# Moving a router's work one score group ahead in a fused patch, attention and expert kernel

## The chip, the core and the metric

The kernel runs on one core of one Trainium2 chip. The time is device microseconds of one execution; the median of the runs of each kernel is compared.

## The reference, cut to what matters

16 images give 36 patch tokens each; with 128 text tokens that makes L = 164 rows of width 128 per image. Behind the tokens come one attention (8 heads, top 25 of 164 keys) and one layer of 64 experts (6 per token) with 2 shared ones.

```python
attn = jnp.einsum('bhle,bhse->bhls', Q, K) / scale
k = min(int(FACTOR * math.log(L)), L)          # 25
topv, top_idx = jax.lax.top_k(attn, k)
sm = jax.nn.softmax(topv, axis=-1)
attn_w = jnp.zeros_like(attn).at[bi, hi, li, top_idx].set(sm)
...
logits = x @ Wr
probs = jax.nn.softmax(logits, axis=-1)
top_w, top_i = jax.lax.top_k(probs, K)         # K = 6
top_w = top_w / jnp.sum(top_w, axis=-1, keepdims=True)
gate = jnp.zeros((N, E)).at[jnp.arange(N)[:, None], top_i].set(top_w)
for e in range(E):
    routed = routed + _swiglu_ffn(x, Wg[e], Wu[e], Wd[e]) * gate[:, e:e + 1]
```

## The kernel before

**Stages.** The first 419 us hold the tokens and a loop over 8 pairs of images (i = 0 to 7), the experts follow to about 715 us, then the sums over each token's six results. Every engine has a program of its own; each is written out by hand, in order, and they meet only in semaphores. The chip never reorders work between groups, so the place of a call in `body` is its place in the engine's queue.

**A pair** has 21 tiles of 128 score rows, in 7 groups of 3 (g = 0 to 6). Every engine's `body(i, first, last)` runs over g. Pairs 0 to 2 are written out, pairs 3 to 6 are a loop on the chip, pair 7 is written out (`last`). `has(i, 2)` means that pair i - 2 exists.

**One score group through the engines.** TensorE makes the scores of group g + 2 (`score_group`, L540 to L547), ScalarE copies them (L816). VectorE finds the 25 largest of each row: four rounds of MAX8 (L1106, L1124, L1139) and MATCH_REPLACE8 (L1118, L1135, L1151), so its first instruction of a group is L1106. ScalarE then sums the kept exponentials (`sum_kept`, L821 to L827), POOL forms the shift (`shifts`, L1005), ScalarE marks what is kept (L830) and takes all exponentials (L837), and POOL multiplies the two (`probabilities`, L1012). TensorE transposes the product two groups later (`prob_transposes`, L557 and L558, both write `b_pt`), ScalarE copies it (L846), and TensorE multiplies it with V (`attend`, L577).

**The router of pair i - 2** is spread over the groups of pair i (pair 7 also holds that of pair 6, from its own lines):

| step | engine, line | place before |
|---|---|---|
| projection to 64 logits | TensorE L1475 (`router.project`) | g 0, behind transposes and scores |
| copy of the logits | ScalarE L1435 (`take_logits`) | g 0, behind the score copy |
| choice: 6 largest | VectorE L1505, L1507 (`choose`) | g 1, behind the first MAX8 |
| pick: marks them | VectorE L1516 (`pick`) | g 1, second round |
| their sum | ScalarE L1441 to L1447 (`sums`) | end of g 1 |
| masks and their running sum | POOL L1529 to L1536 (`marks`) | g 1, behind L1012 |
| rank of each token at its expert | TensorE L1483, L1484 (`rank`) | g 2, behind transposes and scores |
| exponentials, record | ScalarE L1452, L1458 | end of g 2 |
| ranks read | VectorE L1545 (`ranks`) | g 2, in front of the last replacement |
| gates | POOL L1553 to L1556 (`gates`) | g 2 |
| places | POOL L1566, L1568 (`places`) | g 3 |
| 18 scatters of token rows | POOL L1410 (`scatter`) | g 3 of pair i to g 1 of pair i + 1 |

POOL also spreads q (L989) in groups 4 and 6, takes the router's deviation (L1369 to L1376) in group 5 and adds to the base (L1396) in group 6. Where the 18 scatters stand is set by tables: `EARLIER` gives those between the shift and the multiplication of a group, `IN_FRONT` those in front of the shift; the `LAST_` tables are for pair 7. Behind the loop POOL sends 18 scatters from `rec_b` (pair 6) and 18 of pair 7; the experts' first loads wait for all of them.

Of the kernel before, what the change touches and what calls it, by code (L numbers as in the profile page):

```python
# [41 lines left out]
EARLIER = {3: (0, 2), 4: (2, 4), 5: (4, 7), 6: (8, 10), 0: (10, 13), 1: (15, 18)}  # L42
IN_FRONT = {6: (7, 8), 1: (13, 15)}
LAST_EARLIER = {3: (0, 1), 0: (10, 13), 1: (15, 18)}
LAST_FRONT = {1: (13, 15)}
LAST_BEHIND = {3: (1, 3), 4: (3, 18)}
# [260 lines left out]
def attention(nc, es, sb, bank, a, out, v):  # L307
# [5 lines left out]
    with ExitStack() as local:  # L313
# [136 lines left out]
        with nc.Block() as block:  # L450
# [37 lines left out]
            def _(pe):  # L488
# [107 lines left out]
                def body(i, first, last):  # L596
                    for g in range(GROUPS):
                        G = GROUPS * i + g
                        if g == 6 and last:
                            router.project(pe, i - 1, b_q)  # L600
                        if not (first and g < 2):
                            prob_transposes((g - 2) % GROUPS, G - 2)
# [4 lines left out]
                        if g == 0 and has(i, 2):  # L607
                            if isinstance(i, int):
                                pe.wait_ge(r_in, 112)
                                pe.sem_inc(marker, 1)  # L610
                            router.project(pe, i - 2, b_q)
# [15 lines left out]
                        if first and g < 2:  # L627
                            tok.project(pe, 1, b_scores[2], 3 * g, 3 * g + 3)
                        if g == 1 and isinstance(i, int) and i == 1:
                            pe.wait_ge(tok.r_ready, 4)  # L630
                            tok.turn(pe, 0, b_q)
# [7 lines left out]
                        if g == 2 and has(i, 2):  # L639
                            router.rank(pe, i - 2, b_q)  # L640
# [102 lines left out]
            def _(act):  # L743
# [105 lines left out]
                def body(i, first, last):  # L849
                    for g in range(GROUPS):  # L850
# [7 lines left out]
                        if g == 6 and last:  # L858
                            router.take_logits(act, i - 1, b_q)
                        if not (first and g < 2):  # L860
                            take_pt(i if g >= 2 else i - 1, (g - 2) % GROUPS, G - 2)
# [7 lines left out]
                        if g == 0 and has(i, 2):  # L869
                            router.take_logits(act, i - 2, b_q)  # L870
# [99 lines left out]
            def _(po):  # L970
# [44 lines left out]
                def body(i, first, last):  # L1015
                    for g in range(GROUPS):
                        G = GROUPS * i + g
                        back = 2 if g >= 3 else 3
                        if g == 3 and has(i, 2):
# [12 lines left out]
                        if g == 2 and has(i, 2):  # L1032
# [9 lines left out]
                        if g == 2 and has(i, 2):  # L1042
# [35 lines left out]
            def _(ve):  # L1078
# [14 lines left out]
                def body(i, first, last):  # L1093
                    link = Chain(ve, chain)
                    ve.sem_clear(chain)
                    for g in range(GROUPS):
# [10 lines left out]
                        if g == 1 and has(i, 2):  # L1107
                            if isinstance(i, int):
                                ve.wait_ge(r_in, 112)
                                ve.sem_inc(marker, 1)  # L1110
                            router.choose(ve, i - 2)
# [9 lines left out]
                        for rnd in range(1, 3):  # L1121
# [3 lines left out]
                            if g == 1 and rnd == 1 and has(i, 2):  # L1125
# [14 lines left out]
                        if g == 2 and has(i, 2):  # L1140
# [914 lines left out]
```

## Time and profile before

| | before |
|---|---|
| median of 3 runs | 762.96 us (761.48 to 766.79) |
| profiled execution, whole time | 764.58 us |
| span of its profile | 762.7 us |
| busy: PE, DVE, ACT, POOL | 486.6, 594.7, 440.2, 505.4 us |
| share of the chain that ended last | POOL 23%, issue 19%, PE 12%, DVE 8% |
| costliest line | L1705 POOL scatters of the experts, 179.9 us |
| second | L1410 POOL scatters of the router, 126 instructions, 124.0 us |

PE is TensorE, DVE VectorE, ACT ScalarE. The busy shares are averages over stages with different limits: in the loop over pairs DVE is the busiest, behind it POOL. "Idle before" in brackets is the time for which the engine did nothing ahead of an instruction, and what ended it; it is put down to the releaser that came last.

### The profile page before, as it was taken

The numbers are of one execution on the slowest core, as the hardware profiler recorded it, in microseconds if no ns is written. First come the engines' busy times: TensorE is split into PE (matmuls) and PEld (weight loads), VectorE is DVE, ScalarE is ACT, GpSimd is POOL, SyncE is SP. The second block draws the span as 40 slices with busy tenths as digits, with TensorE's granted clock in tenths as the row PEclk, the third lists the DMA queues.
The fourth block names the chain that finished last, engine by engine and source line by source line (L and its number), as shares of the span: only waits on it lengthen the run. The fifth ranks groups of instructions, "written<-read, shape, count | busy, mean of one in ns | idle before, by whom it ended". The sixth has DMA issues, their size and how long they took to land.

```text
span 762.7 us, 16649 instructions
## 1 busy us (share of the span) xinstructions
PE 486.6 (64%) x3100; PEld 397.5 (52%) x3101; DVE 594.7 (78%) x3063; ACT 440.2 (58%) x1466; POOL 505.4 (66%) x633
## 2 busy tenths in 40 slices
PE   4866656657557565666557474787787777777270
PEld 4644545545436444544445253676676667666150
DVE  3899999999999999999997252866766576656187
ACT  2478987787777778777776411544554445444010
POOL 3325344786886868868775772767777777777453
PEclk9968987877686877777765587989999989999776
DMA  9930091010110100101001723444454444443474
GB/s 290 214 65 1 4 413 41 21 47 16 43 38 16 36 28 31 40 19 42 28 32 50 288 71 85 128 124 135 124 145 128 121 127 142 128 121 93 142 235 148
DMA packets 57946, 76.25 MB, mean 100 GB/s; under 512 B 10705, under 2 KB 48146, under 8 KB 57010
## 3 DMA queue, kind: packets, MB, share of 16 engines
q1 hardware_dynamic: 42162, 49.31, 22.7%
q0 software_dynamic: 12096, 24.37, 9.5%
q10 hardware_dynamic: 3648, 2.14, 0.9%
q8 instruction: 12, 0.20, 0.1%
q14 instruction: 28, 0.23, 0.1%
HBM read 43.76 MB, written 32.01 MB: 99 GB/s over the span
## 4 chain that ended last, share of the span: by engine, by line
POOL 23%; issue 19%; PE 12%; DVE 8%; DMA 5%; ACT 4%; ACTq 4%; DVEq 2%; SPq 1%; POOLq 1%
POOL dispatch L1410 11%; POOL results L1705 4%; ACTq L1677 3%; POOL arena L1012 3%; DMA results<-arena,dest 3%; POOL w_d L989 2%; DVE arena L1972 2%; PE b_pt L1740 2%; ACT arena L1781 2%; PE b_x L1730 1%; DMA arena<-dispatch 1%; PE b_scores L1730 1%; PE b_scores L547 1%; DVE arena L1135 1%; DVEq L1677 1%
## 5 line engine op out<-in xcount | busy, mean ns | idle before, releaser
L1705 POOL DMA_INDIRECT results<-arena,dest x186 | 179.9, 967 | 70.9 <-issue 48.7
L1410 POOL DMA_INDIRECT dispatch<-rec,rows_i x126 | 124.0, 984 | 36.8 <-issue 35.6
L557 PE MATMUL b_pt<-mats,arena 128*82 128x128 f32 x168 | 56.1, 351 | 129.3 <-POOL arena L1012 126.7
L557 PEld LDWEIGHTS b_pt<-mats,arena 128*82 128x82 f32 x168 | 25.1, 149 | 151.8 <-issue 147.7
L1135 DVE MATCH_REPLACE8 arena<-arena 128x164 f32<-128x164 f32 x336 | 101.6, 311 | 0.0
L1834 DVE SCALAR_TENSOR_TENSOR arena<-arena,before 128x64 f32<-128x64 f32 x186 | 40.8, 228 | 71.9 <-issue 45.2
L1012 POOL TENSOR_TENSOR arena<-arena 128x492 f32<-128x492 f32 x53 | 65.3, 1232 | 42.0 <-ACT arena L837 41.4
L1781 ACT ACTIVATE arena<-b_pt,arena 128x128 f32<-128x128 f32 x124 | 38.7, 363 | 93.7 <-PE b_pt L1740 34.3
L1124 DVE MAX8 arena<-arena 128x8 f32<-128x164 f32 x336 | 87.2, 313 | 0.0
L1730 PE MATMUL b_scores<-arena 128*128 128x128 f32 x496 | 69.6, 286 | 13.5 <-DVE arena L1818 9.7
L846 ACT ACTIVATE w_d<-b_pt 82x768 f32<-82x768 f32 x56 | 44.7, 798 | 49.2 <-PE b_pt L558 49.2
L1730 PEld LDWEIGHTS b_scores<-arena 128*128 128x128 f32 x496 | 63.3, 200 | 15.8 <-issue 12.0
L1740 PE MATMUL b_pt<-w_d,arena 128*128 x248 | 45.8, 313 | 36.6 <-DVE arena L1823 23.3
L1818 DVE COPY arena<-w_gu 128x256 f32 x186 | 58.4, 316 | 3.4 <-issue 0.3
L837 ACT ACTIVATE arena<-arena,shift 128x164 f32<-128x164 f32 x168 | 59.7, 419 | 1.2 <-POOL shift L1005 0.7
L1740 PEld LDWEIGHTS b_pt<-w_d,arena 128*128 128x128 f32 x248 | 36.8, 213 | 43.9 <-issue 43.1
L558 PE MATMUL b_pt<-mats,arena 128*82 128x128 f32 x168 | 56.8, 354 | 0.0
L824 ACT ACTIVATE kept<-arena,neg_max 128x25 f32<-128x25 f32 x168 | 51.1, 306 | 1.8
L1151 DVE MATCH_REPLACE8 arena<-arena 128x164 f32<-128x164 f32 x168 | 51.4, 311 | 0.0
L1118 DVE MATCH_REPLACE8 arena<-arena 128x164 f32<-128x164 f32 x168 | 50.8, 311 | 0.0
L1106 DVE MAX8 arena<-arena 128x8 f32<-128x164 f32 x168 | 43.8, 315 | 5.7 <-POOL arena L1012 2.2
L1139 DVE MAX8 arena<-arena 128x8 f32<-128x164 f32 x168 | 43.7, 313 | 0.0
(297 smaller groups left out, 1375.2 us busy)
## 6 DMA issues: line engine op xcount, KB each, us to landing
arena<-dispatch SPq DMA_DIRECT2D x186, 96.5 KB
w_gu<-in_w_gu SPq DMA_DIRECT2D x6, 1408.0 KB, 14.3
dispatch<-zeros SPq DMA_DIRECT2D x1, 6176.0 KB, 32.0
arena<-results SPq DMA_DIRECT2D x8, 768.0 KB
w_d<-in_w_d SPq DMA_DIRECT2D x5, 704.0 KB, 9.2
results<-arena,dest POOLq DMA_INDIRECT x186
dispatch<-rec,rows_i POOLq DMA_INDIRECT x126, 2.4
arena<-results SPq DMA_DIRECT2D x8, 216.0 KB
```

The source lines that it names most:

```text
L557: pe.transpose(b_pt[0:HK, 0, t, :], pr[:, 0:HK], ident[:, :])
L558: last = pe.transpose(b_pt[0:HK, 1, t, :], pr[:, HK:L], ident[:, :])
L837: act.activation(e_all[:, slot(g), t, :], scores[:, slot(g), t, :], ACT.Exp, bias=shift[:, slot(g), t:t + 1]).then_inc(ea_ready, 1)
L1012: po.tensor_tensor(e_all[:, slot(g), :, :], e_all[:, slot(g), :, :], work[:, slot(g), :, :], ALU.mult).then_inc(p_ready, 1)
L1124: seen[t] = link(ve.max(top[:, s, t, 8 * rnd:8 * rnd + 8], work[:, s, t, :]))
L1135: seen[t] = link(ve.match_replace(work[:, s, t, :], top[:, s, t, 8 * rnd:8 * rnd + 8], work[:, s, t, :], MARK))
L1410: po.indirect_dma_start(self.dispatch, bass.IndirectOffsetOnAxis(rows[0:m, t, k:k + 1], 0), rec[0:m, t, :], None).then_inc(sent, 16)
L1705: po.indirect_dma_start(results, bass.IndirectOffsetOnAxis(dest[:, j, t:t + 1], 0), y[:, j, t, :], None).then_inc(stored[j], 16)
L1730: last = pe.matmul(b_gu[j % 3][:, half, t, :], w_now[:, j % 3, t, half * D:(half + 1) * D], xT[:, j, t, :], start=True, stop=True)
L1740: last = pe.matmul(b_y[j % 3][:, t, :], hid[:, j, t, :], w_d[:, bass.ds(e[t], 1), :].rearrange("p a n -> p (a n)"), start=True, stop=True)
L1781: act.activation(y[:, j, t, :], b_y[j % 3][:, t, :], ACT.Copy, scale=rec[:, j, t, bass.ds(D + e[t], 1)]).then_inc(y_ready, 1)
L1818: ve.tensor_copy(w_now[:, j % 3, t, :], w_gu[:, bass.ds(e[t], 1), :].rearrange("p a n -> p (a n)")).then_inc(w_ready, 1)
```

## The change

Tables and calls move; no instruction is added or taken away. In pair i the projection now stands first in TensorE's group 0, the copy of the logits ahead of the copy of the transposes, the choice and the pick in VectorE's group 0 (second and third round), the masks in POOL's group 0, the rank matmuls and the reading of the ranks in group 1, the gates in group 1, the places in group 2. The scatters begin in group 2 of pair i and end in group 0 of pair i + 1. Scatters by group, those in front of the shift first:

| group | 0 | 1 | 2 | 3 | 4 | 5 | 6 |
|---|---|---|---|---|---|---|---|
| before | 3 | 2 + 3 | 0 | 2 | 2 | 3 | 1 + 2 |
| now | 2 + 2 | 0 | 2 | 3 | 3 | 2 | 1 + 3 |

```diff
-EARLIER = {3: (0, 2), 4: (2, 4), 5: (4, 7), 6: (8, 10), 0: (10, 13), 1: (15, 18)}
-IN_FRONT = {6: (7, 8), 1: (13, 15)}
+EARLIER = {2: (0, 2), 3: (2, 5), 4: (5, 8), 5: (8, 10), 6: (11, 14), 0: (16, 18)}
+IN_FRONT = {6: (10, 11), 0: (14, 16)}
...
@@ tensor
+                        if g == 0 and has(i, 2):
...
+                            router.project(pe, i - 2, b_q)
                         if not (first and g < 2):
                             prob_transposes((g - 2) % GROUPS, G - 2)
                         if g + 2 < GROUPS:
                             score_group(i, g + 2, G + 2)
                         elif not last:
                             score_group(i + 1, g + 2 - GROUPS, G + 2)
-                        if g == 0 and has(i, 2):
...
-                            router.project(pe, i - 2, b_q)
...
+                        if g == 1 and has(i, 2):
+                            router.rank(pe, i - 2, b_q)
...
-                        if g == 2 and has(i, 2):
-                            router.rank(pe, i - 2, b_q)
@@ scalar
+                        if g == 0 and has(i, 2):
+                            router.take_logits(act, i - 2, b_q)
                         if not (first and g < 2):
                             take_pt(i if g >= 2 else i - 1, (g - 2) % GROUPS, G - 2)
...
+                        if g == 0 and has(i, 2):
+                            router.sums(act, i - 2)
                         if g == 1 and has(i, 2):
-                            router.sums(act, i - 2)
-                        if g == 2 and has(i, 2):
                             router.exponentials(act, i - 2)
@@ gpsimd
-                        back = 2 if g >= 3 else 3
-                        if g == 3 and has(i, 2):
+                        back = 2 if g >= 2 else 3
+                        if g == 2 and has(i, 2):
                             router.places(po, i - 2, router.rows_i, i - 2)
...
+                        if g == 0 and has(i, 2):
+                            router.marks(po, i - 2)
                         if g == 1 and has(i, 2):
-                            router.marks(po, i - 2)
-                        if g == 2 and has(i, 2):
                             router.gates(po, i - 2, router.rec, i - 2)
@@ vector
-                        if g == 1 and has(i, 2):
...
-                            router.choose(ve, i - 2)
...
+                            if g == 0 and rnd == 1 and has(i, 2):
...
+                                router.choose(ve, i - 2)
+                            if g == 0 and rnd == 2 and has(i, 2):
                                 router.pick(ve, i - 2)
...
-                        if g == 2 and has(i, 2):
+                        if g == 1 and has(i, 2):
                             router.ranks(ve, i - 2, b_q)
```

POOL's queue at the start of pair 7, before (from group 0's shift to the masks; L1410 is a scatter, xN how many follow each other):

```order
L1005 TENSOR_TENSOR shift<-neg_max,log_total 128x3
L1410 DMA dispatch<-rec,rows_i 176128x193 x3
L1012 TENSOR_TENSOR arena<-arena 128x492
L1410 DMA dispatch<-rec,rows_i 176128x193 x2
L1005 TENSOR_TENSOR shift<-neg_max,log_total 128x3
L1410 DMA dispatch<-rec,rows_i 176128x193 x3
L1012 TENSOR_TENSOR arena<-arena 128x492
L1529 TENSOR_SCALAR mask<-taken 128x128
```

The same place in the changed kernel:

```order
L1410 DMA dispatch<-rec,rows_i 176128x193 x2
L1005 TENSOR_TENSOR shift<-neg_max,log_total 128x3
L1410 DMA dispatch<-rec,rows_i 176128x193 x2
L1012 TENSOR_TENSOR arena<-arena 128x492
L1529 TENSOR_SCALAR mask<-taken 128x128
```

The masks stand behind the first multiplication of the pair instead of the second; four scatters stand ahead of that first one instead of three, and the five between the two are gone.

TensorE's queue around the rank matmuls in the loop on the chip, before (group 2: the last transpose, the scores of group 4, the ranks, V):

```order
L558 MATMUL b_pt<-mats,arena 82x128
L547 MATMUL b_scores<-arena,w_d 128x164 x3
L1483 MATMUL b_q<-carry,ones_sq 128x192
L1484 MATMUL b_q<-mask,tri 128x192
L577 MATMUL b_x<-w_d,arena 32x164 x8
```

In the changed kernel they stand in group 1, behind the last rows of score group 3:

```order
L542 MATMUL b_scores<-arena,w_d 128x164
L543 MATMUL b_scores<-arena,w_d 32x164
L547 MATMUL b_scores<-arena,w_d 128x164
L1483 MATMUL b_q<-carry,ones_sq 128x192
L1484 MATMUL b_q<-mask,tri 128x192
L577 MATMUL b_x<-w_d,arena 32x164 x8
```

The ranks now follow the transposes of group 6 of the pair before, where they followed those of group 0. 

VectorE's queue in the loop on the chip, before, from the first MAX8 of group 1:

```order
L1106 MAX arena<-arena 128x8 x3
L1505 MAX best<-logits 128x8 x2
L1505 MAX best<-logits 72x8
L1507 MEMSET best 128x3x2
L1118 MATCH_REPLACE arena<-arena 128x164 x3
L1124 MAX arena<-arena 128x8 x3
L1516 MATCH_REPLACE taken<-best,logits 128x66 x2
```

And now, from the first MAX8 of group 0 (the line numbers behind L1106 are five lower in the changed kernel, L1113 is the old L1118):

```order
L1106 MAX arena<-arena 128x8 x3
L1113 MATCH_REPLACE arena<-arena 128x164 x3
L1119 MAX arena<-arena 128x8 x3
L1505 MAX best<-logits 128x8 x2
L1505 MAX best<-logits 72x8
L1507 MEMSET best 128x3x2
L1135 MATCH_REPLACE arena<-arena 128x164 x3
```

The choice stands a round and a group apart from where it was: in group 0, behind the MAX8 of the second round.

## Rows read from the trace of the kernel before

P(g) is the row of L1012 for group g, S(g) that of L1005.

**Rows 1.** Stretches: PE, PEld, DVE, ACT, POOL busy (x count), granted clock, DMA share, GB/s

```profile
300.00:350.00 50.00, 31.19 (x199) 24.25 (x199) 47.57 (x277) 38.04 (x132) 39.09 (x54) 0.73 0.09 30
```

**Rows 2.** Waits of VectorE, 40 to 425 us: total, times, longest

```profile
DVE rows_f L1545 <- PE b_q L1484: 6.9, 5, 1.9
```

**Rows 3.** Timeline of VectorE, pair 5: start, length, operation, count, [idle before <- releaser]

```profile
261.89 0.79 DVE L1106 MAX8 arena<-arena 128x8 f32<-128x164 f32 x3 [1.07 <-ACT arena L816]
...
268.25 0.79 DVE L1106 MAX8 arena<-arena 128x8 f32<-128x164 f32 x3
268.95 0.46 DVE L1505 MAX8 best<-logits 128x8 f32<-128x64 f32 x3
...
275.72 0.78 DVE L1106 MAX8 arena<-arena 128x8 f32<-128x164 f32 x3
...
282.95 0.49 DVE L1545 MAX8 rows_f<-b_q 128x8 f32<-128x64 f32 x3 [1.70 <-PE b_q L1484]
...
284.26 0.78 DVE L1106 MAX8 arena<-arena 128x8 f32<-128x164 f32 x3
...
311.62 0.79 DVE L1106 MAX8 arena<-arena 128x8 f32<-128x164 f32 x3 [1.06 <-POOL arena L1012]
```

**Rows 4.** Timeline of POOL, pairs 5 and 6

```profile
269.86 1.24 POOL L1012 TENSOR_TENSOR arena<-arena 128x492 f32<-128x492 f32 x1
...
288.09 0.19 POOL L1005 TENSOR_TENSOR shift<-neg_max,log_total 128x3 f32<-128x3 f32 x1
288.77 1.10 POOL L1410 DMA_INDIRECT dispatch<-rec,rows_i  x1 [0.48 <-issue]
...
302.62 0.96 POOL L1410 DMA_INDIRECT dispatch<-rec,rows_i  x1 [0.30 <-issue]
...
310.13 1.22 POOL L1012 TENSOR_TENSOR arena<-arena 128x492 f32<-128x492 f32 x1 [0.17 <-ACT arena L837]
...
318.82 1.23 POOL L1012 TENSOR_TENSOR arena<-arena 128x492 f32<-128x492 f32 x1
```

**Rows 5.** Timeline of POOL, end of the loop

```profile
414.23 0.93 POOL L1410 DMA_INDIRECT dispatch<-rec,rows_i  x1 [0.30 <-issue]
419.51 1.11 POOL L1410 DMA_INDIRECT dispatch<-rec_b,rows_b  x1 [4.35 <-DVE rec_b L1556]
```

**Rows 6.** Timeline of ScalarE, pair 5, group 0

```profile
265.20 0.20 ACT L827 ACTIVATE log_total<-total_e 128x3 f32<-128x3 f32 x1
...
268.14 0.37 ACT L1435 ACTIVATE logits<-b_q 128x128 f32<-128x128 f32 x2
```

**Rows 7.** Timeline of TensorE, pair 3 (first two rows), pair 5 (the others)

```profile
171.85 0.28 PE L557 MATMUL b_pt<-mats,arena 128*82 128x128 f32 x1 [3.90 <-POOL arena L1012]
...
174.82 1.32 PE L577 MATMUL b_x<-w_d,arena 82*32 82x164 f32 x16
...
264.00 0.68 PE L1475 MATMUL b_q<-wr,xT 128*128 128x64 f32 x6
...
271.25 0.41 PE L557 MATMUL b_pt<-mats,arena 128*82 128x128 f32 x1 [5.46 <-POOL arena L1012]
...
275.28 0.84 PE L577 MATMUL b_x<-w_d,arena 82*32 82x164 f32 x16
...
281.44 0.85 PE L1483 MATMUL b_q<-carry,ones_sq 128*128 128x192 f32 x2
```

**Rows 8.** Timeline of VectorE: group starts in pairs 2, 3 and 7

```profile
129.96 0.78 DVE L1106 MAX8 arena<-arena 128x8 f32<-128x164 f32 x3
...
136.71 0.78 DVE L1106 MAX8 arena<-arena 128x8 f32<-128x164 f32 x3
...
185.16 0.78 DVE L1106 MAX8 arena<-arena 128x8 f32<-128x164 f32 x3
...
383.12 0.78 DVE L1106 MAX8 arena<-arena 128x8 f32<-128x164 f32 x3
```

**Rows 9.** Timeline of POOL, pair 2, shift of group 1

```profile
131.74 0.20 POOL L1005 TENSOR_TENSOR shift<-neg_max,log_total 128x3 f32<-128x3 f32 x1 [2.23 <-ACT log_total L827]
```

More of the change, by code:

```diff
@@ L41 @@
 KE = 6
-EARLIER = {3: (0, 2), 4: (2, 4), 5: (4, 7), 6: (8, 10), 0: (10, 13), 1: (15, 18)}
-IN_FRONT = {6: (7, 8), 1: (13, 15)}
-LAST_EARLIER = {3: (0, 1), 0: (10, 13), 1: (15, 18)}
-LAST_FRONT = {1: (13, 15)}
-LAST_BEHIND = {3: (1, 3), 4: (3, 18)}
+EARLIER = {2: (0, 2), 3: (2, 5), 4: (5, 8), 5: (8, 10), 6: (11, 14), 0: (16, 18)}
+IN_FRONT = {6: (10, 11), 0: (14, 16)}
+LAST_EARLIER = {2: (0, 1), 0: (16, 18)}
+LAST_FRONT = {0: (14, 16)}
+LAST_BEHIND = {2: (1, 2), 3: (2, 4), 4: (4, 18)}
 ON_DVE = 4
@@ L600, in body @@
                             router.project(pe, i - 1, b_q)
+                        if g == 0 and has(i, 2):
+                            if isinstance(i, int):
+                                pe.wait_ge(r_in, 112)
+                                pe.sem_inc(marker, 1)
+                            router.project(pe, i - 2, b_q)
                         if not (first and g < 2):
@@ L606, in body @@
                             score_group(i + 1, g + 2 - GROUPS, G + 2)
-                        if g == 0 and has(i, 2):
-                            if isinstance(i, int):
-                                pe.wait_ge(r_in, 112)
-                                pe.sem_inc(marker, 1)
-                            router.project(pe, i - 2, b_q)
                         if g == 0:
@@ L868, in body @@
                             copy_scores(i + 1, g + 2 - GROUPS, G + 2)
-                        if g == 0 and has(i, 2):
-                            router.take_logits(act, i - 2, b_q)
                         if g == 0 and not last:
@@ L1031, in body @@
                             router.deviation(po, i - 1)
-                        if g == 2 and has(i, 2):
+                        if g == 1 and has(i, 2):
                             router.shifts(po, i - 2)
@@ L1039, in body @@
                             router.scatter(po, i - 2, *LAST_BEHIND[g])
+                        if g == 0 and has(i, 2):
+                            router.marks(po, i - 2)
                         if g == 1 and has(i, 2):
-                            router.marks(po, i - 2)
-                        if g == 2 and has(i, 2):
                             router.gates(po, i - 2, router.rec, i - 2)
@@ L1106, in body @@
                         seen = [link(ve.max(top[:, s, t, 0:8], scores[:, s, t, :])) for t in range(GT)]
-                        if g == 1 and has(i, 2):
-                            if isinstance(i, int):
-                                ve.wait_ge(r_in, 112)
-                                ve.sem_inc(marker, 1)
-                            router.choose(ve, i - 2)
                         if g == 4 and has(i, 1):
@@ L1124, in body @@
                                 seen[t] = link(ve.max(top[:, s, t, 8 * rnd:8 * rnd + 8], work[:, s, t, :]))
-                            if g == 1 and rnd == 1 and has(i, 2):
+                            if g == 0 and rnd == 1 and has(i, 2):
+                                if isinstance(i, int):
+                                    ve.wait_ge(r_in, 112)
+                                    ve.sem_inc(marker, 1)
+                                router.choose(ve, i - 2)
+                            if g == 0 and rnd == 2 and has(i, 2):
                                 router.pick(ve, i - 2)
@@ L1139, in body @@
                             seen[t] = link(ve.max(top[:, s, t, 24:32], work[:, s, t, :]))
-                        if g == 2 and has(i, 2):
+                        if g == 1 and has(i, 2):
                             router.ranks(ve, i - 2, b_q)
```

## The prediction

> **What bounds the kernel now.** I read the busy time by stretches first. From 300 to 350 us VectorE is busy 47.57 of 50 us and POOL 39.09, with the pauses between POOL's scatters on top [rows 1]. VectorE runs four rounds of maximum and replacement over every score tile; it and POOL pace this half of the kernel. The list of VectorE's waits then shows what little it loses inside the loop: 6.9 us in five waits at L1545, where it takes the ranks [rows 2]. Pairs are i = 0 to 7 and the router works in pairs 2 to 7, so these are the five pairs 3 to 7.
>
> The timeline of VectorE over pair 5 gives the layout [rows 3]. A plain group lasts 6.36 us (261.89 to 268.25). Group 1 carries the choice and the pick of the router and lasts 7.47, so 1.1 more. Group 2 carries the ranks and lasts 8.54: 0.49 for the ranks themselves, 1.70 of waiting. Ranks could start 5.53 us after their group starts (282.95 - 1.70 - 275.72), and the next group starts 1.31 after the ranks start. The pair takes 49.73 (261.89 to 311.62); without the wait it would take 48.03.
>
> What is VectorE waiting for? For the two rank matmuls, which stand behind the transposes and the score group in TensorE's queue; those transposes wait for POOL's multiplication P(g) (L1012). So the question is POOL's place in its own queue. Call S(g) POOL's shift for group g (L1005). From S(2) at 288.09 to P(6) at 318.82 POOL needs 30.73 us [rows 4] with almost no wait; 13 scatters lie in it, each 0.96 plus a pause of 0.30, so 1.26 [rows 4].
>
> After the loop POOL sends 36 scatters in a row. The first waits 4.35 us for VectorE's record at 419.51, while the last scatter of the loop had begun at 414.23 [rows 5]. Everything behind (experts, combination) hangs on these 36, so whatever VectorE's loop gains or loses moves the end one for one, as long as POOL is ready first. It is, with 4.35 us to spare.
>
> **The change, part by part.** Nothing is added or removed: the same 18 scatters per pair, the same matmuls, the same VectorE instructions. Only places move.
>
> *Choice and pick, group 1 to group 0.* Their 1.1 us moves with them: nothing saved. In group 0 the choice stands in the second round, at 1.59 + 0.70 = 2.29 us after the group's start (a round is a quarter of 6.36; 0.70 is 268.25 to 268.95 [rows 3]), so at 264.18 in pair 5. ScalarE must have copied the logits by then. Its sum for group 6 ends at 265.40 (265.20 + 0.20), and the copies cost 0.37 [rows 6]: 265.77, or 1.6 us too late, at the old phase. So a new wait at L1505 is possible, 0 to 1.6 us. It costs nothing of its own while the wait for the ranks behind it is longer, since that one ends at a time that POOL sets: what VectorE loses at the choice it loses less at the ranks.
>
> *Projection and logit copies.* The projection (0.68 us at 264.00 [rows 7]) now delays the transposes behind it by that and by its wait for ScalarE's copy of xT. ScalarE takes those transposes' result only behind its sum, at 265.40. I cost it at nothing; without that cover it would be 0.7 us a pair. The logit copies push ScalarE's work of the group back by 0.37; POOL, which takes it, has scatters to send until then.
>
> *Scatters.* This is the term that counts. Between S(2) and P(6) lay 2 (g3), 2 (g4), 3 (g5), 1+2 (g6), 3 (g0) = 13. Now it is 3, 3, 2, 1+3, 2+2 = 16. The two fewer scatters per group elsewhere come out of the stretch from P(6) to S(2): five before, two now. So S(2) to P(6) becomes 30.73 + 3 x 1.26 - 0.17 (a wait for ScalarE at 310.13 [rows 4] that a later P(5) no longer has) = 34.4 us.
>
> *Ranks, group 2 to group 1.* Before, the rank matmuls hung on P(0), now on P(6), which is one group earlier in the queue but has 3 more scatters ahead of it and none of five behind. From P(6) to the moment when VectorE can take the ranks: 1.39 to the transposes (269.86 to 271.25), 4.03 through transposes and score group 3 (271.25 to 275.28, where the rank now stands), 1.51 for the ranks (281.44 to 282.95): 6.93 us [rows 3, 4, 7]. The masks cost nothing: before, the rank matmuls followed their score group without idle time (281.44 [rows 7]), with the masks ordered behind P(0) as they are behind P(6) now; one matmul more stands in between, so the masks have no less room.
>
> VectorE reaches its ranks at 6.36 + 1.1 + 5.53 = 12.99 us after the pair starts, at 274.88 in pair 5. P(6) was at 269.86; with one more scatter between P(5) and P(6) it is 271.12, and the ranks come at 278.05. The wait would be 3.2 us instead of 1.70 already at the old phase.
>
> *The loop that closes.* S(2) waits for ScalarE's sum of group 2, and that for VectorE's end of group 2: 1.78 us from the start of the next VectorE group to the shift (129.96 to 131.74 [rows 8, 9]). So there is a closed ring: S(2) -> P(6) 34.4, -> ranks 6.93, -> VectorE's group 2 starts 1.31, group 2 6.36, -> S(2) 1.78. Sum 50.8 us a pair. POOL with ScalarE's answers needed 18.23 from P(6) at 269.86 to S(2) at 288.09, with five scatters [rows 4]; with two it is 14.4, and its own ring 34.4 + 14.4 = 48.8. The ring over VectorE comes back to S(2) only after 6.93 + 1.31 + 6.36 + 1.78 = 16.4, so POOL now waits 2 us there. VectorE alone would need 48.03. The ring over both is the longest of the three and sets the pace.
>
> Before, group 3 started at 185.16 in pair 3 and at 383.12 in pair 7 [rows 8]: 197.96 for four pairs, 49.5 each. Now 4 x 50.8 = 203.0: +5.0 us.
>
> Pair 3 comes out of pair 2, whose groups 0 and 1 have no scatters and whose ranks come in time. VectorE starts its group 3 at 136.71 as before [rows 8]; S(2) follows at 138.5, P(6) at 172.9. TensorE ran faster in that pair: transposes and score group took 2.97 (171.85 to 174.82 [rows 7]). Ranks at 178.8 with 2.97, at 179.8 with 4.03; group 3 starts 7.67 later, at 186.4 to 187.5 against 185.16: +1.8 in the middle.
>
> *The end.* 14 scatters instead of 15 in pair 7 behind P(3), so POOL is ready before VectorE's record still. Nothing is given back.
>
> Sum: +5.0 + 1.8 = **+6.8 us**. The profiled execution has a span of 762.7 and took 764.58 in all; the median of the three runs is 762.96, so 769.8 on the median and about 769.5 for a new span.
>
> **Bounds.** The term that I know least is the way through TensorE, 2.97 or 4.03 by its clock. At the mean granted clock of 0.73 [rows 1] both levels, 1.2 and 2.4 GHz, occur; behind 5.46 us of idle time the first transpose took 0.41, behind 3.90 us 0.28 [rows 7]. With 2.97 always the ring is 49.7 and the sum +0.9 + 1.3 = +2. I take 4.03, since the wait for P(6) stays as long as in the row of 5.46. The other unknown is POOL's pauses: 0.48 before the first scatter of a series (288.77), 0.30 inside one (302.62) [rows 4]; the series are cut differently now, up to two first ones more or fewer a pair, 0.3 us, so 1.5 either way. That gives 766.5 to 772.5 for this case.
>
> The Trainium skill says in "TensorE: Matmul & The Clock Gate", Part 1, that a TensorE which sat idle falls back to half of its clock and gets it back only by work. By that rule the ranks stay on the slow way of 4.03, and the sum is the one above; by the best row alone it would be +2. The trace agrees in the two rows named.
>
> **Rivals.**
> 1. *The ranks come in time after all* (what one group of lead seems to give). P(6) would have to begin 12.99 - 6.93 = 6.1 us after the pair starts. It began at +7.97 in pair 5 with a scatter less ahead of it. Should POOL gain that lead anyway, the 6.9 us of [rows 2] go: 756.1. The fewer scatters in g5 speak for it, the 16 against 13 in the ring against it. 6 in 100.
> 2. *Wash*: TensorE keeps its higher clock on the way to the ranks, ring 49.7: about 764.7. The 0.28 row speaks for it, the 0.41 row against. 17 in 100.
> 3. *More than the ring*: S(6) now stands behind two front scatters, ScalarE's exponentials for group 6 wait for it, and P(6) waits for them with only two scatters in between where there were three. If that scatter was the cover, P(6) comes up to 1.26 us later in up to four rings: +5.0, about 774.8. For it speaks only the order of the queue; against it, that no wait stood before P(6) in the rows. 12 in 100.
>
> The forecast has 65 in 100. The range reaches down into the wash and up to the third case: 763.5 to 774.
>
> Faster or slower by over 1% (7.6 us) is about what measurement can tell here: below 755.3 or above 770.6. The forecast lies just under the upper bound, about a third of it above; with most of rival 3 that is 0.34 for slower, 0.06 for faster, 0.60 for the rest.
>
> **What will show it.** Waits at L1545 in all of pairs 3 to 7, about 2.5 us each in pairs 4 to 7, some 11 to 12 in all instead of 6.9; L1505 without much wait in the loop (under 0.5). A wait of about 2 us of POOL at L1005 for log_total in group 3, where there was none. 34.4 us from S(2) to P(6). Pairs of 50.8 us. The first scatter of rec_b near 426, with over 4.35 us of POOL's waiting. No change behind it. Wrong if the pairs take under 49.5 us, if L1545 no longer waits, or if the wait sits at L1505 and the ranks are free.

## The result and the profile after

The changed kernel takes 783.62 us (median of 4 runs, 776.05 to 789.47), the kernel before 763.25 in the same comparison: a ratio of 1.0223 (95% interval 1.0184 to 1.0262). The ratio, and each ratio below, leaves out executions over 1.5% above the fastest of their kernel (here the one of 789.47 us). The forecast was 769.8 with a range up to 774.0; the sign was right, the size was not, and the range missed. The profiled execution took 782.85 us with a span of 780.9, so 18.2 more than the span before.

The stretch that answers to [rows 1], columns as there:

```profile
300.00:350.00 50.00, 31.54 (x192) 24.84 (x191) 45.62 (x265) 36.88 (x129) 38.92 (x52) 0.70 0.09 30
```

VectorE does less in it, 45.62 us instead of 47.57. What it waits for, 40 to 445 us (total, times, longest), where [rows 2] had 6.9 us for the ranks:

```profile
DVE rows_f L1545 <- PE b_q L1484: 13.1, 5, 2.9
DVE stats L1490 <- ACT h_patch L803: 7.6, 3, 3.1
DVE best L1505 <- ACT logits L1435: 5.3, 5, 1.4
```

The waits for the ranks were foreseen, and nearly in size (11 to 12). Two were not: the choice waits for the logits in each of pairs 3 to 7 (under 0.5 us was expected), and the statistics of the pair before (L1490, at the start of group 4) wait for y, the output of the attention.

The start of VectorE's group 3 in pairs 3 and 7, which answers to [rows 8]:

```profile
191.73 0.78 DVE L1106 MAX8 arena<-arena 128x8 f32<-128x164 f32 x3
...
403.33 0.78 DVE L1106 MAX8 arena<-arena 128x8 f32<-128x164 f32 x3
```

Four pairs in 211.60 us: 52.9 each, where 50.8 was forecast. But they aren't alike: the trace has 51.39, 54.41, 51.40 and 54.40. POOL's timeline shows where the 3 us of every second pair are. These are its shifts S(2) and its spreads of q (L989, group 4) in pairs 3 and 4, with P(6) of the first and P(0) and P(1) of the second between:

```profile
193.50 0.20 POOL L1005 TENSOR_TENSOR shift<-neg_max,log_total 128x3 f32<-128x3 f32 x1 [1.73 <-ACT log_total L827]
...
199.37 2.38 POOL L989 TENSOR_TENSOR w_d<-arena,cols 128x1312 f32<-128x1312 f32 x1 [0.36 <-ACT arena L770]
...
228.43 1.23 POOL L1012 TENSOR_TENSOR arena<-arena 128x492 f32<-128x492 f32 x1
...
233.67 1.23 POOL L1012 TENSOR_TENSOR arena<-arena 128x492 f32<-128x492 f32 x1 [1.74 <-ACT arena L837]
...
241.93 1.23 POOL L1012 TENSOR_TENSOR arena<-arena 128x492 f32<-128x492 f32 x1
...
244.90 0.20 POOL L1005 TENSOR_TENSOR shift<-neg_max,log_total 128x3 f32<-128x3 f32 x1 [1.74 <-ACT log_total L827]
...
253.77 2.38 POOL L989 TENSOR_TENSOR w_d<-arena,cols 128x1312 f32<-128x1312 f32 x1 [3.36 <-ACT arena L770]
...
282.84 1.22 POOL L1012 TENSOR_TENSOR arena<-arena 128x492 f32<-128x492 f32 x1
```

From S(2) to P(6) it is 34.93 us in the first case and 37.94 in the second. Take POOL's wait at the spread off, 0.36 and 3.36, and both are 34.57 or 34.58. So this part of the ring has the length that the prediction gave it (34.4), and on top of it lies a wait that the prediction did not have. Before, the spread stood behind the gates, the places and two scatters, and waited for nothing:

```profile
277.33 1.23 POOL L1012 TENSOR_TENSOR arena<-arena 128x492 f32<-128x492 f32 x1
...
282.47 1.24 POOL L1012 TENSOR_TENSOR arena<-arena 128x492 f32<-128x492 f32 x1 [1.45 <-ACT arena L837]
285.59 0.70 POOL L1553 TENSOR_SCALAR rec<-mask 128x192 f32<-128x192 f32 x1 [1.88 <-ACT ex L1452]
...
291.16 1.23 POOL L1012 TENSOR_TENSOR arena<-arena 128x492 f32<-128x492 f32 x1
292.34 2.38 POOL L989 TENSOR_TENSOR w_d<-arena,cols 128x1312 f32<-128x1312 f32 x1
```

The spread needs ScalarE's copy of q (L770), that needs TensorE's projection (L500), and TensorE makes it behind the transposes that wait for P(1), the scores and the output projection (L587 to L594). P(1) stands now behind the gates, the places and two scatters: it starts 1.2 us before VectorE's group 3 (241.93 against 243.12), where it started 1.8 before it (282.47 against 284.26, [rows 3]). The distance from P(0) to P(1) has grown more, from 5.14 us (277.33 to 282.47) to 8.26 (233.67 to 241.93). In that gap TensorE had the rank matmuls before, at 281.44 [rows 7]; now they are done a group earlier, and TensorE stands idle. And POOL has less to do from P(1) to the spread, with gates and places gone from there. TensorE in pair 4 and in pair 5 of the changed kernel:

```profile
243.31 0.41 PE L557 MATMUL b_pt<-mats,arena 128*82 128x128 f32 x1 [4.87 <-POOL arena L1012]
...
248.52 0.63 PE L588 MATMUL b_x<-h_text,mats 128*128 x2
...
251.49 1.46 PE L500 MATMUL b_q<-arena,mats 128*128 128x328 f32 x2
...
297.72 0.41 PE L557 MATMUL b_pt<-mats,arena 128*82 128x128 f32 x1 [4.77 <-POOL arena L1012]
...
301.85 0.39 PE L588 MATMUL b_x<-h_text,mats 128*128 x2
...
303.54 0.82 PE L500 MATMUL b_q<-arena,mats 128*128 128x328 f32 x2
```

and before, in pair 5:

```profile
283.85 0.28 PE L557 MATMUL b_pt<-mats,arena 128*82 128x128 f32 x1 [0.47 <-POOL arena L1012]
...
286.63 0.39 PE L588 MATMUL b_x<-h_text,mats 128*128 x2
...
288.31 0.82 PE L500 MATMUL b_q<-arena,mats 128*128 128x328 f32 x2
```

The transposes now come behind nearly 5 us of idle time and take 0.41 us each (1.2 GHz) instead of 0.28 (2.4 GHz) behind 0.47. In pair 4 everything stays at that level as far as q (0.63, 1.46 us); in pair 5 the clock has come back by the output projection (0.39, 0.82). From the first transpose to the projection of q it takes 8.18 us in the one and 5.82 in the other, 4.46 before.

At the end of the loop, POOL's first scatter of rec_b, which answers to [rows 5]:

```profile
432.04 0.93 POOL L1410 DMA_INDIRECT dispatch<-rec,rows_i  x1 [0.30 <-issue]
439.77 1.10 POOL L1410 DMA_INDIRECT dispatch<-rec_b,rows_b  x1 [6.80 <-DVE rec_b L1556]
```

439.77 against 419.51: 20.26 later. Behind it the span has 341.1 us left, against 343.2 before (341.7 and 343.2 in two more executions of before), so little changes there.

### The profile page after: what moved, and what is told of

Same layout as the page of the kernel before. It is cut to its first block, busy times and chain, and to the rows that moved or that the text cites. A ratio compares the mean times of both kernels' runs of the same rounds, so it can differ in the third digit from the quotient of the medians.

```text
span 780.9 us, 16653 instructions
## 1 busy us (share of the span) xinstructions
PE 512.5 (66%) x3100; PEld 419.3 (54%) x3101; DVE 595.3 (76%) x3063; ACT 442.0 (57%) x1466; POOL 505.0 (65%) x633
## 4 chain that ended last, share of the span: by engine, by line
PE 21%; POOL 17%; issue 17%; DVE 12%; DMA 5%; ACT 5%; DVEq 3%; ACTq 2%; SPq 1%; POOLq 0%
POOL dispatch L1410 9%; POOL arena L1012 3%; DMA results<-arena,dest 3%; POOL results L1705 3%; PE b_pt L557 2%; DVEq L1677 2%; PE b_pt L1740 2%; DVE arena L1972 2%; PE b_x L1730 2%; PE b_pt L558 2%; ACTq L1677 2%; DVE arena L1135 2%; PE b_scores L547 2%; PE b_scores L540 1%; DVE arena L1151 1%
## 5 line engine op out<-in xcount | busy, mean ns | idle before, releaser
L1410 POOL DMA_INDIRECT dispatch<-rec,rows_i x126 | 123.5, 980 | 41.2 <-issue 38.9
L557 PE MATMUL b_pt<-mats,arena 128*82 128x128 f32 x168 | 60.3, 371 | 111.0 <-POOL arena L1012 108.3
L557 PEld LDWEIGHTS b_pt<-mats,arena 128*82 128x82 f32 x168 | 27.1, 161 | 130.5 <-issue 126.5
L1012 POOL TENSOR_TENSOR arena<-arena 128x492 f32<-128x492 f32 x53 | 65.3, 1231 | 46.1 <-ACT arena L837 45.3
L1119 DVE MAX8 arena<-arena 128x8 f32<-128x164 f32 x336 | 87.1, 313 | 0.0
L558 PE MATMUL b_pt<-mats,arena 128*82 128x128 f32 x168 | 60.4, 372 | 0.0
L824 ACT ACTIVATE kept<-arena,neg_max 128x25 f32<-128x25 f32 x168 | 51.1, 306 | 1.8
L1113 DVE MATCH_REPLACE8 arena<-arena 128x164 f32<-128x164 f32 x168 | 50.8, 310 | 0.0
L1106 DVE MAX8 arena<-arena 128x8 f32<-128x164 f32 x168 | 43.7, 313 | 5.7 <-issue 3.9
L540 PE MATMUL b_scores<-arena,w_d 128*128 128x164 f32 x160 | 47.4, 461 | 0.7 <-ACT arena L942 0.7
```

Of the source, the lines that this page charges most:

```text
L557: pe.transpose(b_pt[0:HK, 0, t, :], pr[:, 0:HK], ident[:, :])
L558: last = pe.transpose(b_pt[0:HK, 1, t, :], pr[:, HK:L], ident[:, :])
L1012: po.tensor_tensor(e_all[:, slot(g), :, :], e_all[:, slot(g), :, :], work[:, slot(g), :, :], ALU.mult).then_inc(p_ready, 1)
L1119: seen[t] = link(ve.max(top[:, s, t, 8 * rnd:8 * rnd + 8], work[:, s, t, :]))
L1410: po.indirect_dma_start(self.dispatch, bass.IndirectOffsetOnAxis(rows[0:m, t, k:k + 1], 0), rec[0:m, t, :], None).then_inc(sent, 16)
```

## The experiments

The waits, pairs and rows named below are those of one profiled execution of each kernel. The theories: **A**, TensorE idle ahead of P(1)'s transposes, on its low clock, makes y and q late; **B**, only POOL's ring from S(2) to the ranks; **D**, the early choice. Further ones are named where they come up. All ratios are to the kernel before, on the same chips.

**e1: P(1) ahead of the two scatters.**

```diff
-EARLIER = {2: (0, 2), 3: (2, 5), 4: (5, 8), 5: (8, 10), 6: (11, 14), 0: (16, 18)}
+EARLIER = {3: (2, 5), 4: (5, 8), 5: (8, 10), 6: (11, 14), 0: (16, 18)}
...
+BEHIND = {2: (0, 2)}
...
```

`BEHIND` puts them behind the multiplication, as `LAST_BEHIND` does in pair 7, whose tables move along.

> The changed kernel with one edit: the two scatters of group 2 stand behind POOL's multiplication P(1) and not between the shift and it. The ring from S(2) to P(6) keeps its 16 scatters; only P(1) comes some 2.5 us earlier. Theory A (a late P(1) lets TensorE stand idle, it falls to the low clock, y of the pair before comes late and VectorE waits for ScalarE's h_patch at its statistics): the waits at L1490 in pairs 4 and 6 (2.22 us each) go, TensorE's wait for P(1) falls from 4.87 to about 2.4 us; each pair takes the ring's 51.4 us instead of 51.4 and 54.4 in turn; the time falls by about 6 us from 783.6, to 777 or 778. Theory B (the ring alone, with the statistics' waits a consequence of slow ScalarE or of chance): no change, 782 to 785. Rival C (the first wait, in pair 1, and the later ones have one cause outside the change): as B, with waits at L1490 that stay.

776.26 us, ratio 1.0150 (1.0111 to 1.0190). The pairs take 53.07, 51.00, 51.01 and 52.20 us. In the loop the waits at L1490 shrink to 0.89 and 0.21, those at the spread to 2.05 and 1.37. A had expected none. TensorE's wait for P(1) fell to 3.4 to 3.6 us, not to 2.4. In the two pairs where the spread waits, TensorE made q at 1.2 GHz (1.46 us), in the two others at 2.4 (0.82). So the place of P(1) makes part of the extra in this profile, and this much earlier isn't early enough in each pair. By the times alone that isn't shown: the interval overlaps that of the changed kernel's second series (1.0142 to 1.0239, below).

**e2: work for TensorE in the idle stretch.**

```diff
                             attend(i - 1, 1, 1)
+                        if g == 2 and has(i, 2):
+                            pe.wait_ge(router.rank_read, 3 * (i - 1))
+                            pe.sem_inc(marker, 1)
+                            for _ in range(12):
+                                pe.matmul(b_q[:, 0:P], ident[:, :], ident[:, :], start=True, stop=True)
```

> The changed kernel plus 12 multiplications of 128 columns on TensorE at the end of its group 2 (from the identity into the bank of the ranks, which nobody reads then; about 2 to 3 us of work in an idle stretch of 4.87 us). They compute nothing that is used. Theory A (idle time of TensorE before the transposes of group 1 puts it on the low clock, and out_projection at the low clock makes y late): the first transpose behind them takes 0.28 us and not 0.41, L588 about 0.39 and not 0.63 in every pair, the waits of VectorE at L1490 in pairs 4 and 6 (2.22 us each) go, the pairs take 51.4 us each, total about 777. Theory B (the clock does not matter, only POOL's ring): 783 to 786. If the matmuls themselves delay the chain instead: above 786.

774.53 us, ratio 1.0122 (1.0089 to 1.0155). TensorE in pair 4 (the first row is the added work):

```profile
233.03 2.94 PE L647 MATMUL b_q<-mats 128*128 128x128 f32 x24
...
238.06 0.28 PE L557 MATMUL b_pt<-mats,arena 128*82 128x128 f32 x1 [2.08 <-POOL arena L1017]
...
240.83 0.39 PE L588 MATMUL b_x<-h_text,mats 128*128 x2
...
242.51 0.82 PE L500 MATMUL b_q<-arena,mats 128*128 128x328 f32 x2
```

The transposes run at 0.28, no statistics and no spread wait, and the pairs take 51.03, 51.03, 51.04 and 49.85 us. Three of them are the bare ring: 34.57 + 7.02 + 1.31 + 6.36 + 1.78 = 51.04. The ranks still cost 2.5 to 3.3 us of waiting in four of the five pairs. So both theories hold, side by side: A for the extra of every second pair, B for the rest. This profile is the fastest of e2's five executions (770.64 us), and the same twelve multiplications did not do it in e6, below.

**e3: only the choice, pick, sums and masks early**, with the ranks, gates, places and the old tables of scatters as before.

> Only one half of the change: projection, copies of the logits, choice, pick, their sum and the masks stand one group ahead as in the changed kernel; rank matmuls, reading of the ranks, exponentials and record, gates, places, the tables of the scatters stand as before. So the ring from S(2) to the ranks is the old one: 13 scatters to P(6), two more and one to P(0), ranks in group 2. Theory A/B (the loss comes from the scatters and ranks, POOL's ring): 762 to 765, VectorE waits about 1 us a pair at L1505 for the logits but as much less at L1545; pairs of 49.4 to 49.7 us. Rival D (the early choice is what costs, by its wait for the logits at L1505, 5.3 us in all in the changed kernel, and by TensorE's projection ahead of the transposes): about 768 to 770, pairs 1 us longer.

775.30 us, ratio 1.0127 (1.0093 to 1.0160): both expectations were wrong, A and B by 10 us. The pairs take 51.1 us. POOL's timeline shows why:

```profile
275.24 1.23 POOL L1012 TENSOR_TENSOR arena<-arena 128x492 f32<-128x492 f32 x1
276.56 0.90 POOL L1529 TENSOR_SCALAR mask<-taken 128x128 f32<-128x128 f32 x2
...
278.12 0.32 POOL L1536 TENSOR_TENSOR carry<-carry,mask 128x64 f32<-128x64 f32 x1
...
284.71 1.23 POOL L1012 TENSOR_TENSOR arena<-arena 128x492 f32<-128x492 f32 x1
```

The masks stand between P(6) and P(0), and that stretch takes 9.47 us where it took 7.47 (269.86 to 277.33). With the ranks hanging on P(0), the masks are in the ring. In the changed kernel the ring leaves POOL at P(6), ahead of them, so there they cost nothing.

**e5: e3 with the masks back behind P(0).**

```diff
-                        if g == 0 and has(i, 2):
+                        if g == 1 and has(i, 2):
                             router.marks(po, i - 2)
```

> As e3_choice_only, but POOL's masks stand where they were before, behind P(0) and not between P(6) and S(0). The reading of e3_choice_only's trace: P(6) to P(0) took 9.47 us there against 7.47 before, since the 1.9 us of the masks now stand in the ring from S(2) over P(0) to the ranks. Theory A: without that, pairs of 49.4 to 49.7 us, waits for the ranks of 1 to 1.5 us less the wait at the choice, 763 to 768 by the luck of pair 1. Rival D (the early choice costs by itself, by its wait for the logits or by the projection ahead of the transposes): pairs stay at 51.1, 773 to 775.

764.75 us, ratio 0.9986 (0.9959 to 1.0013). The early projection and choice are free, D falls. VectorE waits about 1 us more a pair at L1505 (10.1 us in all instead of 5.4), and 1.5 at L1545 instead of 6.9. Four pairs take 197.95 us, before 197.96. The 10.5 us between e3 and e5 are the masks, but for a wait of 3.2 us in pair 1 (below) that e3's profile has and e5's has not.

**e4: one scatter out of the ring.**

```diff
-EARLIER = {2: (0, 2), 3: (2, 5), 4: (5, 8), 5: (8, 10), 6: (11, 14), 0: (16, 18)}
+EARLIER = {2: (0, 2), 3: (2, 5), 4: (5, 8), 5: (8, 10), 6: (11, 14), 0: (16, 17), 1: (17, 18)}
...
```

> The changed kernel with one scatter moved from group 0 to group 1 (between shift and multiplication there). By the queue's numbers it leaves the stretch from S(2) to P(6)? No: P(6) is issued in group 0, so the fourth scatter of group 0 leaves the ring of 16 for 15, and joins the stretch from P(6) to S(2), where POOL waits 1.8 us. Theory B (the ring over POOL and VectorE's ranks sets the pace): S(2) to P(6) falls from 34.9 to 33.7 us, the pair from 51.4 to about 50.2, in five pairs (3 to 7) together about 6 us: 777 to 778. P(1) isn't moved relative to its shift, so the waits at L1490 may stay (theory A says they do, 2.2 us in one or two pairs). Rival E (the clock of TensorE alone makes the loss, not the ring): no change, 782 to 785.

773.46 us, ratio 1.0113 (1.0080 to 1.0147). Against the ratios of the changed kernel (1.0223, and 1.0191 in a second series) that is 6 to 8 us less, where B gave 6. Of the expected 1.26 us per scatter 1.1 shows once the spread's wait is taken off. S(2) to P(6), and POOL's wait at the spread, in the four rings from pair 3 to pair 7:

| kernel | scatters | S(2) to P(6) | spread's wait | difference |
|---|---|---|---|---|
| changed | 16 | 34.93, 37.94, 34.93, 37.93 | 0.36, 3.36, 0.35, 3.37 | 34.57, 34.58, 34.58, 34.56 |
| e1 | 16 | 36.60, 34.54, 34.54, 35.92 | 2.05, 0, 0, 1.37 | 34.55, 34.54, 34.54, 34.55 |
| e2 | 16 | 34.57, 34.57, 34.57, 34.56 | none | the same |
| e4 | 15 | 35.08, 36.99, 33.78, 34.88 | 1.60, 3.53, 0.30, 1.47 | 33.48, 33.46, 33.48, 33.41 |
| e6 | 15 | 36.39, 34.77, 36.19, 34.62 | 2.91, 1.30, 2.72, 1.23 | 33.48, 33.47, 33.47, 33.39 |
| t3 | 14 | 31.73, 31.49, 31.50, 31.49 | none | the same |

So one scatter is worth 1.1 us; t3, with two fewer and the series cut anew, has 3.1 less. e4's profile gains more at TensorE: P(6) to the ranks takes 6.1 to 6.6 us in three of these rings instead of 7.02, and the wait in pair 1 is 1.0 instead of 3.1.

**e6: e2 and e4 together.**

> e2_warm and e4_scatter_to_g1 together: 12 idle multiplications on TensorE at the end of group 2, and one scatter of group 0 moved behind the shift of group 1, so that 15 and not 16 stand between S(2) and P(6). e2_warm took 51.03 us a pair, with S(2) to P(6) of 34.57. Theory B (the ring): 33.3 us and 49.8 us a pair, waits for the ranks of 1.2 us less than in e2_warm (2.5), 5 pairs x 1.26 = 6 us off its 774.5: 768 to 769. If e4_scatter_to_g1 gained its 10 us by the clock alone, there is nothing left to gain here: 774.

769.96 us, ratio 1.0079 (1.0046 to 1.0112). The time is near what B gave, on another path: the difference is that of e4, but the spread's waits stay (table), where e2 had none. TensorE in pair 4 of e6:

```profile
238.80 0.28 PE L557 MATMUL b_pt<-mats,arena 128*82 128x128 f32 x1 [2.17 <-POOL arena L1017]
...
239.39 0.42 PE L557 MATMUL b_pt<-mats,arena 128*82 128x128 f32 x1
...
241.88 0.63 PE L588 MATMUL b_x<-h_text,mats 128*128 x2
```

The clock falls in the middle of the transposes, behind 2.17 us of idle time, where it held behind 2.08 and, in pair 3, behind 2.18 in e2. Such filling helps, but not surely.

**The changed kernel once more.**

> The changed kernel itself once more, to see what of its loss is there every time. If the waits at L1490 come from the order of work alone, the same ones return with the same lengths: 3.1 us in pair 1, 2.2 in pairs 4 and 6, and the ratio to before is 1.022 again. If they come from the phase of TensorE's clock, which differs between executions, their number and lengths change: between none and one in each pair, the time then between about 772 and 790; the waits for the ranks stay at 2.5 to 2.9 in each pair all the same. The wait in pair 1 (where the change moves no instruction) is then no part of the change: it may be there or not.

784.16 us (median of 6, 776.06 to 788.05), ratio 1.0191 (1.0142 to 1.0239). In the loop the same waits return almost to the hundredth: 2.23 and 2.22 at L1490 in pairs 4 and 6, spreads of 3.37 and 3.36, ranks 2.51 to 2.90. So the pattern of long and short pairs isn't chance in these two executions; only the wait in pair 1 is another (4.2 for 3.1). What the executions at the lower end (776 us) have in its place isn't known, since neither was profiled.

**The kernel before, twice.**

> The kernel before once more. Pair 1 holds no work of the router, and the change moves nothing in it. If the wait of VectorE at L1490 in pair 1 (3.1, 4.2, 2.8, 3.2, 1.0 and 2.6 us in six kernels, none in three others) is a matter of TensorE's clock in one execution, it can stand here too; if it is a fruit of the change it never does. Without it 762 to 764, with it 3 us more.

> As before_b, a third execution of the kernel before: the wait at L1490 in pair 1 comes or does not, by chance; the pairs 3 to 7 take 49.4 to 49.7 us in any case and show no wait at L1490.

764.37 and 761.09 us, no wait at L1490 in pair 1 in either, nor in the first profile. The changed kernel had 3.1 and 4.2 there; e1, e3 and t2 2.6 to 3.2; e4, e6, e7 and t3 1.0; e2, e5 and t1 none. All of them do the same work up to pair 1, and TensorE's clock parts already in it. In each of the nine profiles with this wait the transposes of pair 1's group 0 or, in e1, of its group 1 ran at 0.42 us, in the six without it none did; so the wait goes with the low clock. A transpose of group 0 before, and the same in the changed kernel:

```profile
72.89 0.27 PE L557 MATMUL b_pt<-mats,arena 128*82 128x128 f32 x1
```

```profile
74.24 0.42 PE L557 MATMUL b_pt<-mats,arena 128*82 128x128 f32 x1
```

The order of work in pair 1 alone isn't the cause, since e2, e5 and t1 have it too. Whether the changed program meets the wait more often than the one before by more than chance stays open; two profiles against three can't say.

**e7: q ahead of y.** Which wait makes the long pairs, POOL's at the spread (theory P) or VectorE's at the statistics (theory V)?

```diff
@@ tensor
+                        if g == 3 and has(i, 2) and not last:
+                            pe.wait_ge(router.rank_read, 3 * (i - 1))
+                            pe.sem_inc(marker, 1)
+                            project_q(i + 1)
                         if g == 3 and not first:
                             out_projection(i - 1)
@@ scalar
+                            if has(i, 2) and not last:
+                                take_q(i + 1)
                             if not first:
                                 take_y(i - 1)
```

The calls behind, `project_q` and `take_q`, stay for the first two pairs alone.

> The changed kernel with one order swapped in pairs 2 to 6: TensorE makes q of the next pair (L500) ahead of the output projection and not behind it, and ScalarE copies q (L770) ahead of y. In the changed kernel's trace POOL's spread of q (L989, group 4) waits for that copy: 3.36, 0.35 and 3.37 us in pairs 4, 5 and 6, and S(2) to P(6) less this wait is 34.57 in each. Theory P (the long pairs of 54.4 us come from POOL's wait at the spread): S(2) to P(6) is 34.57 in every pair, the pairs take 51.0 us, time 5 to 9 us less: 775 to 778. Theory V (they come from VectorE's wait for h_patch at L1490, 2.22 us, which stays or grows by 0.8 to 1.5 us as y now comes behind q): pairs of 54.4 us or more stay, 784 to 787.

776.12 us, ratio 1.0147 (1.0111 to 1.0183). POOL's spread and VectorE's statistics in pair 4:

```profile
245.80 2.39 POOL L992 TENSOR_TENSOR w_d<-arena,cols 128x1312 f32<-128x1312 f32 x1
```

```profile
247.07 0.48 DVE L1493 BATCH_NORM_STATS2 stats<-h_text 128x6 f32 x2 [1.37 <-ACT h_patch L804]
```

No spread waits, and the pairs take 50.97, 51.13, 51.18 and 51.18 us: the long ones are gone though the statistics wait in every pair, 1.28 to 1.40 us. P holds. One number is off: S(2) to P(6) is 35.2 to 35.3 and not 34.57, while P(6) to the ranks is 6.3 to 6.4 and not 7.02. In pair 4, against e2's rows, 0.5 us of the 0.7 more lie at S(3), which waits 0.20 for ScalarE's log_total and whose first scatter follows after 0.48 us instead of 0.17; the rest is at S(5), which waits 0.35 instead of 0.18.

**t1 to t3: the early router with fewer scatters in the ring.** Three scatters stand behind P(1), one in group 1, 14 between S(2) and P(6).

```diff
-EARLIER = {2: (0, 2), 3: (2, 5), 4: (5, 8), 5: (8, 10), 6: (11, 14), 0: (16, 18)}
-IN_FRONT = {6: (10, 11), 0: (14, 16)}
+EARLIER = {3: (3, 6), 4: (6, 8), 5: (8, 11), 6: (12, 14), 0: (14, 17), 1: (17, 18)}
+IN_FRONT = {6: (11, 12)}
+BEHIND = {2: (0, 3)}
...
```

> The changed kernel with other tables: 14 scatters between S(2) and P(6) and not 16 (3 behind P(1) in group 2, 3 in group 3, 2 in 4, 3 in 5, 1 in front and 2 behind the shift in 6, 3 in 0, 1 in 1). The ring theory: S(2) to P(6) 34.57 - 2 x 1.26 = 32.05 us, then 7.02 to the ranks, 1.31, 6.36, and 1.73 to 0.5 to S(2): 48.0 to 48.5, which is below POOL's own 48.8; pairs of about 49 us, waits for the ranks under 1 us. P(1) comes early, so waits at L1490 fall off except by the clock. About 762 to 766 with the luck of pair 1. If the pairs stay at 51, the ring isn't what sets them.

> t1_ring14 with the 12 idle multiplications of e2_warm at the end of TensorE's group 2. If late y by the low clock costs something still in t1_ring14, this is 1 to 4 us faster (760 to 763); if the ring and the choice's wait are all that is left, it's the same within 1 us.

> t1_ring14 with the same swap. There POOL's spread waited 1.60 us in pairs 3 and 5, and these took 50.4 us against 48.5 and 47.9 of the others. Theory P: all pairs 48.0 to 48.8, 3 to 4 us less than t1_ring14's 764.8, so about 761, under the kernel before (765.8) by 0.6%. Theory V: 764 to 767, since y is later for VectorE's statistics.

t1: 764.78 us, ratio 1.0007 (0.9979 to 1.0035); the ranks no longer wait, but the spread does in every second pair (1.60), the pairs in which q is made at 1.2 GHz. t2: 760.22 us, ratio 0.9927 (0.9904 to 0.9950). t3: 762.19 us, ratio 0.9976 (0.9954 to 0.9997). VectorE's group 3 in pairs 3 and 7 of t2:

```profile
187.46 0.78 DVE L1112 MAX8 arena<-arena 128x8 f32<-128x164 f32 x3
...
381.04 0.79 DVE L1112 MAX8 arena<-arena 128x8 f32<-128x164 f32 x3
```

193.58 us for four pairs, 48.4 each, close to the 48.03 that the prediction gave VectorE alone. t2 is the fastest kernel here, 5.5 us under the one before; its twelve idle multiplications bring half a per cent more than t3's plain swap, by the two ratios. The early router with its scatters elsewhere brings nothing alone (t1). Whether these multiplications, or the swap, would do as much for the kernel before wasn't tested, so the 5.5 us aren't shown to be the early router's.

## Why the prediction missed

The rise of rec_b's first scatter, 20.26 us, against the forecast's sum of 6.8, term by term:

| term | forecast | measured |
|---|---|---|
| ring in pairs 4 to 7 | 4 x 50.8: +5.0 | 4 x 51.04: +6.2 |
| spread's wait in these | 0 | 0.36 + 3.36 + 0.35 + 3.37: +7.4 |
| way from pair 2 into pair 3 | +1.8 | 51.76 against 48.45: +3.3 |
| pair 1 | 0 | +3.3 |

- **The ring: right, piece by piece.** S(2) to P(6) without the spread's wait 34.57 (forecast 34.4, or 34.34 by its own terms), to the ranks 7.02 (6.93), to group 2 1.31, group 2 6.36, to S(2) 1.78. POOL's wait of 2 us at S(2) is there (1.73 to 1.81), and the ranks wait 13.1 us (11 to 12). e2 shows the ring bare, e4 and e6 its slope by one scatter.
- **Choosing 4.03 and not 2.97 for the way through TensorE: right, but by a reason that did not hold.** The transposes ahead of the ranks took 0.41 each in all five pairs. But I took it because the wait for P(6) would stay near 5.46 us. It was 3.93 to 4.23, close to the 3.90 behind which [rows 7] have 0.28, so the value was partly luck. And of the two rows named only the one of 5.46 agrees with the rule that I took from the Trainium skill, "TensorE: Matmul & The Clock Gate", Part 1; the one of 3.90 doesn't.
- **"The same matmuls ... Only places move": the step that failed.** The sum had no term for a wait of POOL between S(2) and P(6), and that wait came to 7.4 us in four rings, with 0.70 more in pair 2. I followed what stands ahead of P(6), and never P(1), though the change puts gates, places and two scatters ahead of it. From P(1) runs a second chain, over TensorE's transposes, output projection and q to POOL's own spread. Wholly at 2.4 GHz it is in time (e2); with transposes and scores at 1.2 GHz it lacks 0.36 us, with all of it as far as q at 1.2 GHz 3.36. The rows for it were in the trace before: POOL took 9.87 us from P(1) to the spread (282.47 to 292.34) and did not wait there; now the same way takes 8.5 without the spread's wait (11.84 less 3.36), 1.74 of it POOL's wait at S(2). I used the clock rule for one chain and not for the other. The Trainium skill, in "TensorE: Matmul & The Clock Gate", Part 1, shows a loop that idles at the same place in each round and so pays for the low clock each time; the 0.41 of the first transposes in every pair here is of that kind, but how long the low clock lasts alternates, and the long waits come in every second pair.
- **"L1505 under 0.5": wrong, at no cost.** It waits 0.68 to 1.44 us a pair, inside the 0 to 1.6 that the working gave; e5 shows that the wait for the ranks falls by as much.
- **POOL's own ring, 48.8: too long, at no cost.** The 18.23 us from P(6) to S(2) held waits of POOL, 1.45 ahead of P(1) and 1.88 ahead of the gates. t2's pairs take 48.4.
- **"The masks cost nothing": right for this kernel, by luck of the place.** I argued by TensorE's queue. e3 shows that on POOL they cost 1.7 us a pair as soon as the ring runs over P(0).
- **Pair 3: forecast +1.8, measured +3.3.** P(6) to the ranks was 7.01 there too, at the low clock, which is 0.5 over the middle of the two ways; the spread's wait in pair 2 is 0.70.
- **Pair 1: +3.3, not of the change's moves,** as far as can be said. Without it the time would still lie above the range.
- **Rival 3** (more than the ring, 774.8) had the right direction. Its mechanism, S(6) and the exponentials, isn't what the trace shows; no wait stands before P(6).
- **No change behind the loop: right.** 2.1 us less than in the profile before; three executions of before differ by 1.5 there.

## What to carry to other kernels

When a block moves in an in-order queue, list every instruction that it is moved in front of, and follow each to its own consumers, not only the chain that bounds now. A chain with slack at TensorE's full clock may have none at half of it, so price it at both, above all where the move itself makes the engine idle ahead of it. And split a ring's time into instructions and waits: the difference was the same to a few hundredths in three of the four kernels with 16 scatters (in e7 other waits of 0.7 us came in), which named the extra at once.

## What the chip showed that I had not expected

- The low clock came and went in a fixed pattern of two pairs, and the same in two executions: long, short, long (54.41, 51.40, 54.40 and again 54.41, 51.38, 54.40), with 4.87 and 4.77 us of idle time ahead of the same transposes.
- Idle time alone didn't tell the clock: behind 2.08 and 2.18 us it held (e2), behind 2.17 us it fell in the middle of six transposes (e6).
- TensorE's clock parted between executions by 73 us, ahead of all that differs: 0.27 or 0.42 us for the same transpose, and up to 4.2 us of waiting in pair 1, always with the low clock.
